# Input layer of a small MLP: w1 stored so that the rows read together are neighbours in HBM

### Which function is being tuned?

```python
B, N, C = (4096, 48, 48); HD1, HD2, NRD = (512, 256, 2)
oh = jax.nn.one_hot(z, C, dtype=jnp.float32).reshape(B, N * C)
x = oh @ w1.T + b1                                  # w1: 512 x 2304
x = jax.nn.relu(_bn(x, g1, be1, m1, v1))
x = x @ w2.T + b2
x = jax.nn.relu(_bn(x, g2, be2, m2, v2))
for i in range(NRD):
    r = x
    h = jax.nn.relu(_bn(x @ rw1[i].T + rb1[i], rg1[i], rbe1[i], rm1[i], rv1[i]))
    h = _bn(h @ rw2[i].T + rb2[i], rg2[i], rbe2[i], rm2[i], rv2[i])
    x = jax.nn.relu(h + r)
return (x @ wout.T + bout).reshape(-1)
```

### What does the change do?

A chunk of w1 has 128 rows of 2 KB, and row p goes to partition p. Before, row p lay at place p of the chunk's 256 KB in HBM. After, the row for partition 8e + r (e from 0 to 15, r from 0 to 7) lies at place 16r + e. The host lays the array out so, and the load's source pattern has three dimensions (16, 8, 512) instead of two. The destination, the size, the number and the order of the loads are the same; the table `W1_LOADS`, which was 18 ones, is gone.

```diff
-W1_LOADS = [1] * 18
-W1_FIRST = [sum(W1_LOADS[:i]) for i in range(len(W1_LOADS))]
-LOAD_OF_CHUNK = [i for i, n in enumerate(W1_LOADS) for _ in range(n)]
+DMA_ENGINES = 16
...
-            def load_w1(i):
-                chunks = slice(W1_FIRST[i], W1_FIRST[i] + W1_LOADS[i])
-                rows = slice(W1_FIRST[i] * P, (W1_FIRST[i] + W1_LOADS[i]) * P)
-                sp.dma_start(w1_raw[:, chunks, :],
-                             w1_t[rows, :].rearrange("(p c) h -> p c h", c=W1_LOADS[i])
-                             ).then_inc(w1_in[i], 16)
+            def load_w1(k):
+                rows = w1_t[k * P:(k + 1) * P, :].rearrange("(r e) h -> e r h", e=DMA_ENGINES)
+                sp.dma_start(w1_raw[:, k, :], rows).then_inc(w1_in[k], 16)
...
-        "w1_t": np.concatenate([chunks[first:first + n].transpose(1, 0, 2).reshape(n * P, HD1)
-                                for first, n in zip(W1_FIRST, W1_LOADS)], axis=0),
+        "w1_t": chunks.reshape(CHUNKS, DMA_ENGINES, P // DMA_ENGINES, HD1)
+                      .transpose(0, 2, 1, 3).reshape(CHUNKS * P, HD1),
```

More of the change, by code:

```diff
@@ L51 @@
 FILL = TB // 2
-assert sum(W1_LOADS) == CHUNKS and M1 == 2 * M2 and P == NG * CG
+assert M1 == 2 * M2 and P == NG * CG
 PARTS = 2
@@ L135, in mlp_kernel @@
         z_wide_in = [sem(f"z_wide_in{g}") for g in range(1, GROUPS)]
-        w1_in = [sem(f"w1_in{i}") for i in range(len(W1_LOADS))]
+        w1_in = [sem(f"w1_in{i}") for i in range(CHUNKS)]
         vectors_in = sem("vectors_in")
@@ L192, in sync_program @@
             sp.dma_start(z_rows[:, :], z_t[:NG, :]).then_inc(z_in, 16)
-            for i in range(len(W1_LOADS)):
+            for i in range(CHUNKS):
                 load_w1(i)
@@ L350, in scalar_program @@
             for k in range(HALVED):
-                act.wait_ge(w1_in[LOAD_OF_CHUNK[k]], 16)
+                act.wait_ge(w1_in[k], 16)
                 for cols in HALVES:
@@ L475, in vector_program @@
                 for h, cols in enumerate(HALVES):
-                    split_lo(k, cols, w1_in[LOAD_OF_CHUNK[k]], 2 * k + h + 1)
+                    split_lo(k, cols, w1_in[k], 2 * k + h + 1)
             for k in range(HALVED, CHUNKS):
                 make_onehot(k)
-                split_lo(k, slice(0, HD1), w1_in[LOAD_OF_CHUNK[k]], pieces_through(k))
+                split_lo(k, slice(0, HD1), w1_in[k], pieces_through(k))
             fold_batch_norm()
```

### What does the profiler show before the change?

The page is one execution under the profiler, slowest core; times in us unless marked ns, Lnnn a source line. Parts: engine busy times, 40 slices in busy tenths (PEclk is TensorE's granted clock), DMA queues, the critical chain, the costliest instruction groups (busy, mean ns, idle before and its releaser), DMA issues.

```text
span 62.1 us, 778 instructions; the slowest of 8 cores (61.3 to 62.1 us)
## 1 busy us (share of the span) xinstructions
PE 59.5 (96%) x280; PEld 48.2 (78%) x280; DVE 28.9 (47%) x70; ACT 26.7 (43%) x50; POOL 1.0 (2%) x7
## 2 busy tenths in 40 slices
PE   5999999999999999999999999999999999999980
PEld 1347888888888888888888888888888888888950
DVE  3459897754999789997300000000000055401871
ACT  5424641606980298300000556314066624853851
POOL 6000000000000000000000000000000000000000
DMA  0498858999699999741000000000000000000000
GB/s 0 98 240 169 294 145 289 238 223 390 203 260 191 354 417 396 325 180 42 0 0 0 0 0 0 0 0 0 0 0 11 0 0 0 0 0 0 0 0 1
DMA packets 3337, 6.93 MB, mean 112 GB/s; under 512 B 628, under 2 KB 630, under 8 KB 3206
## 3 DMA queue, kind: packets, MB, share of 16 engines
q1 hardware_dynamic: 3332, 6.89, 39.0%
q10 hardware_dynamic: 2, 0.00, 0.0%
HBM read 6.89 MB, written 0.00 MB: 111 GB/s over the span
## 4 chain that ended last, share of the span: by engine, by line
PE 95%; ACT 1%; issue 0%; ACTq 0%
PE fc_ps L220 54%; PE fc_ps L268 14%; PE even_ps L268 11%; PE odd_ps L268 6%; PE fc_ps L292 4%; PE fc_ps L225 2%; PE odd_ps L280 1%; PE fc_ps L280 1%; ACT y_row L393 1%; PE fc_ps L287 1%; PE even_ps L298 1%; PE odd_ps L295 0%; ACTq L391 0%
## 5 line engine op out<-in xcount | busy, mean ns | idle before, releaser
L220 PE MATMUL fc_ps<-onehot,w_hi 128*128 128x512 f32 x72 | 21.9, 400 | 0.1
L220 PE MATMUL fc_ps<-onehot,w_lo 128*128 128x512 f32 x72 | 21.4, 392 | 0.0
L220 PEld LDWEIGHTS fc_ps<-onehot,w_hi 128*128 128x128 f32 x72 | 13.6, 191 | 3.4 <-DVE onehot L406 0.5
L220 PEld LDWEIGHTS fc_ps<-onehot,w_lo 128*128 128x128 f32 x72 | 13.7, 190 | 3.1
L425 DVE TENSOR_TENSOR w_lo<-w_raw,w_hi 128x512 fp32r<-128x512 f32 (+1 forms) x21 | 12.5, 608 | 3.0 <-ACT w_hi L357 2.3
L357 ACT ACTIVATE w_hi<-w_raw 128x512 fp32r<-128x512 f32 x15 | 9.5, 633 | 8.1 <-DMA w_raw<-w_t 7.8
L491 DVE SCALAR_TENSOR_TENSOR presum<-even_ps,bn_scale,x 128x256 f32<-128x256 f32 x4 | 1.8, 483 | 23.5 <-PE even_ps L268 23.5
L343 ACT ACTIVATE h<-fc_ps,bn_shift,bn_scale 128x512 f32<-128x512 f32 x4 | 3.1, 780 | 8.2 <-PE fc_ps L220 8.2
L417 DVE TENSOR_SCALAR onehot<-z_wide,cats 128x512 fp32r<-128x512 int32 x12 | 5.7, 478 | 0.8 <-DMA z_wide<-z_t 0.8
L386 ACT ACTIVATE x<-presum,bn_shift 128x256 f32<-128x256 f32 (+1 forms) x8 | 3.5, 479 | 3.2 <-DVE presum L491 3.2
L268 PE MATMUL fc_ps<-x,dense_w 128*128 128x256 f32 x16 | 3.8, 379 | 0.0
(11 more groups left out here) (57 smaller groups left out, 34.3 us busy)
## 6 DMA issues: line engine op xcount, KB each, us to landing
w_raw<-w_t SPq DMA_DIRECT2D x18, 256.0 KB, 10.0
dense_w<-dense_t SPq DMA_DIRECT2D x1, 1536.0 KB, 14.0
z_wide<-z_t SPq DMA_DIRECT2D x2, 256.0 KB
vectors<-bn_vectors SPq DMA_DIRECT2D x1, 35.0 KB, 11.0
z_rows<-z_t SPq DMA_DIRECT2D x1, 32.0 KB, 1.7
wout<-wout_t SPq DMA_DIRECT2D x1, 1.0 KB, 10.7
bout_sb<-bout SPq DMA_DIRECT2D x1, 0.0 KB
y<-y_row SPq DMA_DIRECT2D x1, 0.5 KB
```

The costliest lines, as they stand in the source:

```text
L220: return nc.tensor.matmul(fc1_ps[m][:, :], w[:, k, cols], onehot[:, k % SLOTS, :], start=first, stop=last)
```

### What were the times without the change?

| what | us |
|---|---|
| median of 3 runs (63.61 to 67.53) | 63.71 |
| the profiled execution's own time | 63.68 |
| its span on the slowest core (61.3 to 62.1 over the cores) | 62.1 |
| PE busy | 59.5 (96%) |
| DVE busy | 28.9 (47%) |
| ACT busy | 26.7 (43%) |

### What was expected?

The prediction took TensorE to bound the kernel, with only the first w1 chunk's landing on the path. From 63.7 us it took off 0.1 us for an earlier first chunk: 63.6 us, range 62.9 to 64.4.

### What happened to the run time?

Slower: a run takes 1.5% more time than it did.

The changed kernel takes 65.64 us (median of 6 runs, 64.62 to 65.79), the kernel before 64.19 us beside it (median of 6, 63.61 to 67.53). The ratio is 1.015, 95% interval 1.008 to 1.022: slower, by more than the measurement is uncertain, but whether by over 2% stays open. (This ratio goes by the runs counted as undisturbed, and that leaves out four of the changed kernel's six for being over 1.5% above its fastest, though the clock read 1.00 on all their cores, so it makes the loss rather too small.) In five of the six runs one or two cores have a span of 64.0 to 64.3 us, while the middle ones lie at 62.3 to 62.9; in the sixth run, the one of 64.62 us, the slowest core has 63.1. The profiled execution of the changed kernel took 65.64 us, with a span of 64.0 us on the slowest core, core 7 (61.8 to 64.0 over the cores).

A forecast was written before the change was run, and what follows sets the result against it.

The forecast's parts named there:

- the change moves only the HBM addresses: At the w1 loads: only the addresses that DMA engines read together change; packets, bytes, destinations and order stay.
- its only term: At the start of the first layer: an earlier first chunk gains 0.1 us, a small part of at most about 0.45.
- the slower way: w1 loads a third slower: seventh chunk's products wait some 3.5 us, giving 67.2 us; slower by over 2% had chance 0.09.
- only the first chunk lies on the path: At TensorE's start: first chunk lands at 4.28 us, weight load starts at 4.81; other ScalarE waits cost nearly nothing.
- the slack: At the seventh chunk: rounded by 15.2 us, TensorE comes to it at 16.1, so about 1 us to spare.

### Why was the prediction wrong?

The prediction was 63.6 us, within 62.9 to 64.4; the kernel took 65.64 us against 64.19 beside it, slower and beyond the range (the ratio is 1.015, with an interval of 1.008 to 1.022).

**The main cause.** The new source pattern of a w1 load has three dimensions instead of two. The first load takes longer to issue (0.63 us instead of 0.39), its first packet leaves later (0.90 instead of 0.58 us after z's), and its rounding begins at 4.77 instead of 4.08 us on the mean of the cores. TensorE, whose fill products have run out, starts the first layer late, and on one or two cores that haven't reached the upper clock level by then it also starts slowly. With the three-dimensional pattern kept, but each DMA engine's 16 KB back in one piece of its own, the kernel took 65.79 us against 64.46, the full loss. With the first chunk's load alone in the new form it took 65.77 against 64.22, also the full loss. So the loss needs neither the new place of the rows nor the other 17 loads. Of the 0.69 us by which the rounding is later, the issue and the first packet account for about 0.3; the rest passes between the first packet and the landing, though the first 128 packets of w1 have a median of 84 ns in both kernels, and where it goes stays open.

**The step that failed: "the change moves only the HBM addresses".** The prediction took packets, bytes, destinations and order as unchanged and built its sum on a first chunk that lands no later: its only term was 0.1 us of gain from an earlier one. The counts are unchanged, but the loads were issued 0.63 us apart (3.75 over 6) instead of 0.46, a packet's median grew from 84 to 131 ns, and the first chunk came 0.69 us later. The diff showed the new form of the pattern; the prediction mentioned it only in the price of the slower way.

**Right in the main: only the first chunk lies on the path.** The prediction saw that TensorE waited for its rounding and not for the one-hot that the row names, and allowed an earlier landing 0.45 us of gain. The same reading works in the other direction, one for one and without a bound, and that was not written down: 0.58 us between the slowest cores of the two kernels. On other cores of the change a later chunk was on the path too: at the seventh chunk core 4 lost about 0.8 us and core 0 about 0.3, and neither was the slowest.

**Missed: what late first products do to TensorE's pace.** The sum has no term for it. After the change, cores 1 and 7 were idle for about 0.5 us ahead of the first layer while TensorE was still at the lower clock level (its fill products 0.21 us apart), and the next pairs are 0.85 us apart instead of 0.46, up to 9 us: four pairs, at 0.39 us each, or about 1.6 us, of which the core that was slowest before had already paid 0.3. The first layer's products take 34.99 us instead of 33.70. Idle time alone doesn't do it: where the fill products had gone over to 0.11 us apart, cores stayed at the fast pace through 0.90 us of idle time (core 3 after) or 0.46 and 0.62 us (cores 1 and 7 before). Nor did every core pay that was idle at the lower level: cores 0, 2 and 5 after, idle for 0.38 to 0.47 us, had one slow pair at most, and what sets them apart stays open. The time is that of the slowest core, so one such core suffices. With nine fill products instead of five the first rounding is nearly as late and the mean span of the cores is nearly the same (62.57 us instead of 62.64), but no core had the slow pairs, and the kernel took 64.57 us against 64.22: a difference of 0.35 instead of 1.45. The intervals of the two ratios (1.001 to 1.020, and 1.008 to 1.022) overlap, so the size is rough; but all four runs lie below 65 us, as one of six of the change does.

**The way to a slower kernel had the right origin and the wrong chunk.** It named the new pattern, but priced it at the seventh chunk: 67.2 us with loads a third slower, the seventh chunk landing at 18.9 us. The stream did become about 28% longer (last packet 26.8 instead of 20.9 us after z's first), but the seventh chunk's rounding began at 15.5 us on the mean of the cores, instead of 13.3 before, and the slack took up nearly all of that, since each new chunk is needed only every 1.83 us (eight products at 0.229). With the first chunk alone in the old form, and the slow stream kept, the kernel took 64.65 against 64.22, and the mean span of its cores is 0.2 us over before instead of 0.5.

What stays open: why the longer pattern makes packets longer as well, and how much neighbouring rows add (131 ns in the change, 116 ns with the pattern alone). No two-dimensional pattern reads the rows in the new order, so the place alone wasn't tried. For the time it makes no difference that these runs show.

### What carries over to other kernels?

A layout that is to help a transfer has a second side, the access pattern that it takes: compare the issue time and the first packet of the load, not only the bandwidth. When a stage is bound by compute behind a single first load, that load's lateness counts one for one, while what the others lose disappears into slack as long as there is some. Filler work that keeps TensorE busy should last until the latest time at which its first data can come on any core, at least on cores that are still at the lower clock level, or the delay is paid again in pace. And look at all cores, not only the slowest: here the mean over the cores shows what the late load cost, and the slowest core what it cost in pace.

### What did the runs show of the hardware?

- Loads of 256 KB with a source of 16 x 8 x 512 elements were issued about 0.63 us apart, loads of 128 x 512 about 0.46 us (six in 3.75 to 3.84 us, and in 2.75 to 2.77), whether or not the source was contiguous. The first packet came 0.3 us later, and packets of 2 KB had a median of 116 to 131 ns instead of 84 ns.
- With rows of 2 KB that lie 4 KB apart the median of 84 ns and the issue time stayed, but the kernel took 66.65 us against 64.39, with late loads on single cores; whether the place of the rows brought them isn't shown.
- TensorE ran 512-column products 0.43 us apart for over 3 us after it had been idle for about 0.5 us at the lower level. Idle times of 0.46 to 0.90 us on cores that had reached the upper level had no such effect.
- A granted clock of 1.00 in a view can stand for a trace without a clock record. The distance between products is the better witness.
